# Order of the last weight load, and which engine makes the low parts of the routed weights, in an attention and mixture-of-experts block

**Profile.** One profiled execution on the slowest core, in us unless ns is written; L12 is line 12 of the kernel. 1 busy time (PEld: TensorE's weight loads), 2 busy tenths in 40 slices (PEclk: granted clock), 3 DMA queues, 4 the chain that ended last, 5 costly groups with the idle time before them and its releaser, 6 DMA issues.

```text
span 925.2 us, 14604 instructions
## 1 busy us (share of the span) xinstructions
PE 803.4 (87%) x4180; PEld 615.3 (67%) x4181; DVE 501.3 (54%) x1286; ACT 351.6 (38%) x676; POOL 334.0 (36%) x344
## 2 busy tenths in 40 slices
PE   4785999999998875799999999999259999999981
PEld 2552666666765534588888888888247788888871
DVE  2572767767766542474344434433665666666651
ACT  2223665666665661333233333322612222222220
POOL 3001022122121010137574373463513665655454
PEclk9795999999999986899999999999669999999997
DMA  8973637747547211854430330310903665665566
GB/s 143 233 195 101 195 106 202 218 120 205 179 128 251 82 46 46 279 179 134 129 95 29 114 94 20 118 64 24 208 20 78 97 107 92 102 95 92 93 139 154
DMA packets 106871, 115.74 MB, mean 125 GB/s; under 512 B 35038, under 2 KB 85582, under 8 KB 106702
## 3 DMA queue, kind: packets, MB, share of 16 engines
q1 hardware_dynamic: 73624, 85.15, 31.6%
q0 software_dynamic: 16640, 18.95, 12.7%
q10 hardware_dynamic: 16565, 11.12, 4.4%
HBM read 61.67 MB, written 57.41 MB: 129 GB/s over the span
## 4 chain that ended last, share of the span: by engine, by line
PE 39%; DMA 8%; DVE 7%; issue 2%; ACT 2%; POOLq 1%; SPq 0%; DVEq 0%; ACTq 0%; POOL 0%
PE bank L1631 11%; PE bank L1632 10%; PE bank L1633 10%; DMA sums<-ys,tile_home 7%; PE bank L1704 5%; DVE w_lo L1560 2%; PE bank L1681 1%; DVE x_sb L1549 1%; PE bank L1697 1%; DVE act_s L1522 1%; ACT act_hi L1398 1%; DMA w<-in_L_ffn_routed_w_dram 1%; ACT act_s L1396 1%; DVE act_lo L1525 0%; DMA xT<-xn2T_cols 0%
## 5 line engine op out<-in xcount | busy, mean ns | idle before, releaser
L1356 POOL DMA_INDIRECT sums<-ys,tile_home x80 | 123.8, 1548 | 121.4 <-DVE ys L1588 71.5
L861 DVE TENSOR_REDUCE mx<-S 128x2 f32<-128x308 f32 x256 | 107.4, 470 | 45.5 <-PE S L1036 44.1
L1631 PE MATMUL bank<-xT_hi,s_hi 128*128 128x512 f32 x256 | 100.6, 393 | 1.7 <-DVE act_s L1522 1.2
L1522 DVE TENSOR_TENSOR act_s<-act_s,bank 128x512 f32<-128x512 f32 x64 | 44.0, 687 | 104.5 <-ACT act_s L1396 104.4
L1632 PE MATMUL bank<-xT_lo,s_hi 128*128 128x512 f32 x256 | 100.3, 392 | 0.0
L1633 PE MATMUL bank<-xT_hi,s_lo 128*128 128x512 f32 x256 | 99.6, 389 | 0.0
L693 ACT ACTIVATE probs<-S 128x512 f32<-128x512 f32 x160 | 89.9, 601 | 15.2 <-PE S L1048 8.3
L1631 PE MATMUL bank<-w_hi,xsT_hi 128*128 x160 | 71.0, 444 | 25.4 <-DVE xsT_lo L1567 25.3
L1330 POOL DMA_INDIRECT slots_x<-w,idx x64 | 65.7, 1026 | 72.3 <-DMA w<-xn_rows 50.8
L1396 ACT ACTIVATE act_s<-bank 128x512 f32<-128x512 f32 x64 | 38.2, 597 | 123.4 <-PE bank L1633 123.4
L1704 PE MATMUL bank<-w,hidT 128*128 x320 | 82.5, 380 | 0.4 <-issue 0.4
(11 more groups left out here) (177 smaller groups left out, 1590.0 us busy)
## 6 DMA issues: line engine op xcount, KB each, us to landing
q_st<-query_rows SPq DMA_DIRECT2D x48, 256.0 KB, 4.5
slots_x<-zeros SPq DMA_DIRECT2D x40, 256.0 KB, 4.4
xs<-slots_x ACTq DMA_DIRECT2D x78, 128.0 KB
w<-in_L_ffn_routed_w_dram SPq DMA_DIRECT2D x4, 1792.0 KB, 16.7
x_sb<-in_x_dram SPq DMA_DIRECT2D x8, 512.0 KB, 5.7
query_rows<-qh SPq DMA_DIRECT2D x16, 256.0 KB, 2.0
query_rows<-ql SPq DMA_DIRECT2D x16, 256.0 KB, 2.0
xn_rows<-xn2c SPq DMA_DIRECT2D x8, 512.0 KB, 5.5
```

The source lines that it names most:

```text
L861: v.reduce_max(mx[:, t, :, p], bank(q, kind, u)[:, 0:2 * SK].rearrange("p (k i) -> p i k", i=2), AX).then_inc(sa_read, 1)
L1356: pool.indirect_dma_start(out=sums, out_offset=bass.IndirectOffsetOnAxis(ap=tile_home[i][:], axis=0), in_=ys[i][:], in_offset=None, comput ...
L1522: v.tensor_tensor(act_s[m % 4][:], act_s[m % 4][:], bank[2 + m % 2][:], ALU.mult).then_inc(prod_ready, 1)
L1631: mm(out_, lhs_hi, rhs_hi, start=start, stop=False)
```

**Timings so far.**

| | before |
|---|---|
| time, median of 3 runs | 924.09 us (923.26 to 925.74) |
| profiled execution | 926.87 us, span 925.2 us |
| granted TensorE clock, mean | 0.941 |
| PE busy | 803.4 us (87%) |
| DVE busy | 501.3 us (54%) |
| ACT busy | 351.6 us (38%) |
| POOL busy | 334.0 us (36%) |

**Reference program.**

```python
def _swiglu(x, w1, w2, w3):
    return jax.nn.silu(x @ w1) * (x @ w2) @ w3
shared_out = sum of _swiglu(x, w1, w2, w3)      # w1, w2: 256 x 1024, w3: 1024 x 256
_, top_idx = jax.lax.top_k(sigmoid(x @ router_w) + expert_bias, 2)
for w1, w2, w3, g in routed experts:            # w1, w2: 256 x 256, w3: 256 x 256, 16 of them
    acc = acc + _swiglu(xf, w1, w2, w3) * g[:, None]
x = x + tanh(g_ffn) * (shared_out + acc)
```

**Patch.** The last load of routed weights stands in the queue ahead of the store of chunk 6's sums and of the wait that this store has. GpSimd makes no low parts; VectorE makes all 16.

```diff
@@ SyncE
-                for c in range(NCH - 3, NCH - 1):
-                    sp.wait_ge(h_done, HT * (c + 2))
-                    store_base(c)
+                sp.wait_ge(h_done, HT * (NCH - 1))
+                store_base(NCH - 3)
                 for i in range(2):
                     sp.wait_ge(rows_placed[i], NCH // 2 * N_SCATTER)
                 load_w12(slice(0, EARLY))
+                sp.wait_ge(h_done, HT * NCH)
+                store_base(NCH - 2)
@@ GpSimd
-                for n in POOL_SPLITS:            # (1, 4, 7, 10, 13)
-                    e = split_order[n]
-                    pool.wait_ge(w12_hi_ready, n + 1)
-                    g.tensor_tensor(w12_lo[:, e], w12[:, e], w12_hi[:, e].bitcast(F32), ALU.subtract
-                                    ).then_inc(w12_ready_pool, 1)
@@ VectorE
                 for n, e in enumerate(split_order):
                     if n == 2:
                         add_outputs(NCH - 1)
-                    if n not in POOL_SPLITS:
-                        dve.wait_ge(w12_hi_ready, n + 1)
-                        v.tensor_tensor(w12_lo[:, e], w12[:, e], w12_hi[:, e].bitcast(F32), ALU.subtract
-                                        ).then_inc(w12_ready, 1)
+                    dve.wait_ge(w12_hi_ready, n + 1)
+                    v.tensor_tensor(w12_lo[:, e], w12[:, e], w12_hi[:, e].bitcast(F32), ALU.subtract
+                                    ).then_inc(w12_ready, 1)
@@ TensorE
-                pe.wait_ge(w12_ready, E - len(POOL_SPLITS))
-                pe.wait_ge(w12_ready_pool, len(POOL_SPLITS))
+                pe.wait_ge(w12_ready, E)
```

More of the change, by code:

```diff
@@ L1105, in flamingo_block @@
         split_order = up_only + [e for e in range(E) if e not in up_only]
-        POOL_SPLITS = (1, 4, 7, 10, 13)
         LATE = E - 4 * KC * CH // (NR * D)
@@ L1166, in flamingo_block @@
         w12_loaded, w12_hi_ready = sem("w12_loaded"), sem("w12_hi_ready")
-        w12_ready, w12_ready_pool = sem("w12_ready"), sem("w12_ready_pool")
+        w12_ready = sem("w12_ready")
         we_loaded = sem("we_loaded")
```

**Effect.** Run time went down by 0.76%.

| | before | after | after, run again |
|---|---|---|---|
| median | 923.51 us, 6 runs | 916.58 us, 6 runs | 916.85 us, 6 runs |
| range | 920.27 to 925.74 | 914.31 to 917.99 | 915.86 to 917.96 |
| ratio to before, 95% interval | | 0.9924 [0.9903, 0.9945] | 0.9900 [0.9881, 0.9919] |
| span of the profiled execution | 925.2 us | 915.0 us | 916.3 us |

The kernel is faster, by 0.8%. The repetition was compared with 29 runs of the kernel before on the same chip, whose median was 925.80 us.

What follows compares the result with a forecast made beforehand. The prediction took TensorE to bound most of the span, idle between shared and routed stage while VectorE finished the low parts; 5.2 us by the load plus 3.3 by the split made 8.5 us, giving 915.8 us, between 913.0 and 918.5.

Steps and rivals of the forecast that it cites:

- the load was held back by a store it has nothing to do with: Last routed-weight load, queued behind chunk 6's store: could go at about 637.5 instead of 648.97 us, gaining about 5.2 us.
- GpSimd's help cost more than it gave: Low parts of the routed weights: VectorE alone makes all sixteen about 1.15 us apart, gaining about 3.3 us.
- the two engines' instructions that block each other: Low parts before the routed stage: VectorE is fast alone, 1.21 us, but takes turns beside GpSimd, up to 3.375 us.
- The rival: ScalarE's casts or other traffic slow VectorE's subtractions: sixteen take 33 us, kernel 930 us; slower was given 0.03.
- the rest only shifts: Routed stage behind the passage: should only shift, with stores, tile loads and the table of homes coming earlier too.
- TensorE's slow clock after its pause stays as it is: TensorE's start of the routed stage: its slow clock after the pause should stay unchanged.
- The total: Whole kernel: 915.8 us predicted, between 913.0 and 918.5 us.
- the sum: Passage before the routed stage: 8.5 us go, about 5.2 by the load and 3.3 by the split.

**Why the prediction was right.**

The main cause of the faster time: TensorE's first routed product waits for the last low part of the routed weights (value less rounded copy, made by a subtraction), and this chain became 8.84 us shorter (32.67 to 23.83 us from the last up projection of the shared stage to the first routed product), 5.3 us by the earlier load and 3.5 us by taking GpSimd out of making the low parts. The medians fell by 6.9 us (923.51 to 916.58) and, in a second comparison, by 8.95 us (925.80 to 916.85).

- **That the load was held back by a store it has nothing to do with** was right. It was said that the load could be issued at about 637.5 us; it went at 635.98 instead of 648.97, when the last row scatter had landed. ScalarE's idle time of 5.24 us ahead of the high parts vanished. With the new order in the queue alone, the passage got 5.32 us shorter and the kernel took 919.36 us where the one before took 925.80; 5.2 us had been forecast for this part.
- **That GpSimd's help cost more than it gave** was right, and so was the size: 3.3 us forecast, 3.48 measured in the passage when only the split was changed (922.69 us where the one before took 925.80). The bill is in the trace of the kernel before. GpSimd took five subtractions off VectorE, which are worth 5 x 1.14 = 5.7 us (in the changed kernel fourteen take 15.98 us). In return it made four of VectorE's take 3.36 us and one 1.82 instead of 1.22, 4 x 2.14 + 0.60 = 9.2 us. 9.2 - 5.7 = 3.5 us.
- **That it is the two engines' instructions that block each other** was argued from a spread of durations (1.21 to 3.375 us) and then shown: with five idle subtractions put on GpSimd in the changed kernel, for which no engine waits, the passage grew by 6.9 us and the kernel took 923.81 us instead of 916.85. An instruction of VectorE that started 0.06 us after one of GpSimd ended 1.08 us after that one's end. What the runs show is that the two take turns; which part of the chip they share, no run here tells. The Trainium skill, in "SBUF — State Buffer", section "Who interferes with whom", says that a VectorE instruction with two inputs in SBUF contends with a GpSimd instruction that reads SBUF, and that the lock on the shared ports is exclusive. The traces agree with the contention: VectorE's subtraction took 2.91 us beside one of GpSimd's of 1.90 us, 1.22 us alone.
- **The rival**, that VectorE's subtractions were slow because of ScalarE's casts or the transfers, fell: in the changed kernel all sixteen took 1.215 to 1.226 us while casts and loads ran. The Trainium skill, in "VectorE: DVE Perf Modes", section "The TRN2 errata", gives (N + 151)/0.96 ns for an fp32 addition of two tensors with N elements per partition. Taken for this subtraction, with N = 1024, that makes an estimate of 1224 ns; the trace's median is 1222 ns.
- **That the rest only shifts** held within the variation between traces: from the first routed product to the end it was 243.96 us before, and 242.73 and 244.39 us in two traces after.
- **That TensorE's slow clock after its pause stays as it is** missed in the traces: the slow stretch lasted 5.0 us before and 3.8 and 3.7 us in the two traces after. It was 5.0 us with the split changed alone and 3.3 us with the load moved alone, so whether the change shortens it is open. The forecast put this term at nothing. At 0.43 us for a product instead of 0.23, the 1.25 us less of it in the first trace after are worth about 0.6 us, an estimate.
- **The total** was put at 8.3 us under the measured median and at 8.5 us by the sum. The sum was 0.3 us short of the 8.84 us in the traces: VectorE was done at 671.2 and not at 671.7 us, of which 0.1 us is that the shared stage ended that much earlier in this trace. The medians' 6.9 and 8.95 us lie on either side of it. That 915.8 us came so near the measured 916.58 is in part luck, since the kernel before had medians of 923.51 and 925.80 us in the two comparisons, 2.3 us apart.

**What to carry to other kernels.**

When two engines share out one list of elementwise work, compare the duration of an instruction beside the other engine with that of one alone: here 3.36 us against 1.22 us meant that a subtraction given to GpSimd saved VectorE 1.14 us and, four times of five, cost it 2.14 us. All together the "helper" lengthened the work by 3.5 us, and work on it that nobody waited for lengthened it by 6.9 us. The one subtraction that GpSimd began while VectorE was on chunk 7's sums (657.85 to 660.30 us) cost VectorE only 0.60 us, in its next instruction, and saved 1.14; leaving just that one to GpSimd should gain some 0.5 us on the changed kernel. That is an estimate from these rows and was not tried. In an in-order queue, look at each wait in front of a load that something on the path needs: the load inherits all of them. Moving it up to its own condition gave back the whole idle time of the engine behind it; nothing else moved at that time (from 636 to 648 us the kernel before had no transfer running).

**What was not expected.**

- The additions of chunk 7's sums, which read one operand from PSUM, were not slowed by GpSimd: four took 1.65 us both beside a subtraction of GpSimd (653.79 to 655.70 us, in the kernel with the idle subtractions) and without one, in the changed kernel. The Trainium skill, in "SBUF — State Buffer", section "Who interferes with whom", says that a VectorE instruction with at most one SBUF input stays clear of GpSimd, outside the modes that use both ports; these rows agree.
- After its pause TensorE runs its first products at the slow clock, 0.43 us apart instead of 0.23: the granted clock is 0.52 in this stretch, near the lower of its two levels (1.2 GHz), and 1.00 (2.4 GHz) behind it. The shorter pause did not shorten this stretch in any regular way. It lasted 5.0 us before (20.40 us idle ahead of it) and 3.8 us after (15.75 us idle), but 5.0 us with the split changed alone (15.75 us idle) and 3.3 us with the load moved alone (20.47 us idle). The pieces of the chain of waits that show it, each with its start and its share of the chain in us, first of the kernel with the load moved alone:

```profile
676.68 0.43 PE bank L1632
677.11 0.43 PE bank L1633
677.53 0.43 PE bank L1634
677.96 0.37 PE bank L1682 x2
```

and of the kernel with the split changed alone:

```profile
678.29 0.43 PE bank L1674 x2
678.72 0.43 PE bank L1624
679.14 0.43 PE bank L1625
679.57 0.43 PE bank L1626
680.00 0.37 PE bank L1624
```

What decides when the clock rises was not tried. The difference of some 1.7 us in the length of the slow stretch is four products, which cost 0.20 us more each, 0.8 us in all, an estimate. Whether it also differs between executions of one kernel is not shown: the changed kernel's two traces have 3.8 and 3.7 us.
